# Sixteen expert and feed-forward gates per pair: ScalarE's Silu in place of Tanh and a VectorE step

**Profiler page.** How to read it: one execution, slowest core, us unless ns; L and a number is a source line. 1 busy time by engine, 2 the same in 40 slices (tenths; PEclk the granted TensorE clock), 3 DMA queues, 4 the chain that set the end, 5 groups by cost and what they waited for, 6 DMA issues and landing times. The chain is left out here.

```text
span 1779.9 us, 38609 instructions
## 1 busy us (share of the span) xinstructions
PE 1460.5 (82%) x11601; PEld 1161.2 (65%) x11601; DVE 1322.3 (74%) x2888; ACT 753.6 (42%) x1627; POOL 774.6 (44%) x1324
## 2 busy tenths in 40 slices
PE   2447776888989898989898988989898989895786
PEld 2234554567777676768676867767676767675675
DVE  4668768588888889797888788888889795643343
ACT  1232626353636263635454453536263635241121
POOL 1000051616453545445454635454545444636543
PEclk9767868699989899999999998989999989987798
DMA  6222313164646556564747273646555464743765
GB/s 199 80 89 92 107 62 119 57 221 143 212 141 176 189 159 203 151 203 128 222 134 224 98 237 122 196 148 171 199 159 199 136 220 124 251 135 128 238 215 161
DMA packets 205088, 286.86 MB, mean 161 GB/s; under 512 B 36544, under 2 KB 167872, under 8 KB 200800
## 3 DMA queue, kind: packets, MB, share of 16 engines
q1 hardware_dynamic: 172048, 246.82, 42.1%
q0 software_dynamic: 25824, 27.35, 7.1%
q10 hardware_dynamic: 7088, 11.29, 1.8%
HBM read 211.06 MB, written 66.72 MB: 156 GB/s over the span
## 5 line engine op out<-in xcount | busy, mean ns | idle before, releaser
L941 POOL DMA_INDIRECT out_x<-ys,blk x134 | 223.3, 1666 | 400.2 <-issue 204.7
L1819 PE MATMUL bank<-xs_hi,wring 128*128 128x256 f32 x804 | 264.1, 328 | 34.4 <-DVE arena L1403 14.2
L1459 DVE TENSOR_REDUCE mneg<-bank 128x2 f32<-128x512 f32 (+1 forms) x384 | 236.9, 683 | 34.6 <-PE bank L1702 33.9
L1835 PE MATMUL y_ps<-wring,h 128*128 128x128 f32 (+1 forms) x1608 | 244.1, 296 | 9.6 <-DVE h L1527 7.6
L1835 PEld LDWEIGHTS y_ps<-wring,h 128*128 128x128 f32 (+1 forms) x1608 | 215.5, 203 | 37.0 <-issue 10.7
L1821 PE MATMUL bank<-xs_lo,wring 128*128 128x256 f32 x804 | 235.8, 293 | 3.0 <-issue 2.8
L1820 PE MATMUL bank<-xs_hi,wring 128*128 128x256 f32 x804 | 235.9, 293 | 1.7 <-issue 1.4
L1176 ACT ACTIVATE tt<-bank 128x512 f32<-128x512 f32 x201 | 119.8, 597 | 242.9 <-PE bank L1821 227.5
L1128 ACT ACTIVATE arena<-bank 128x512 f32<-128x512 f32 x384 | 197.7, 610 | 24.0 <-PE bank L1702 16.4
L1819 PEld LDWEIGHTS bank<-xs_hi,wring 128*128 128x128 f32 x804 | 163.1, 203 | 54.3 <-issue 47.7
L804 POOL TENSOR_TENSOR rstd_a<-ve_a,mhalf 128x4 f32<-128x4 f32 x48 | 55.4, 1153 | 305.5 <-DVE ve_a L1338 301.6
(11 more groups left out here) (253 smaller groups left out, 2988.6 us busy)
## 6 DMA issues: line engine op xcount, KB each, us to landing
wring<-w_all SPq DMA_DIRECT2D x201, 640.0 KB
blk<-queue SPq DMA_DIRECT2D x67, 272.0 KB, 8.1
q_stack<-q_rows SPq DMA_DIRECT2D x16, 1024.0 KB
k_stack<-k_rows SPq DMA_DIRECT2D x16, 1024.0 KB
rows<-mod_rows SPq DMA_DIRECT2D x32, 384.0 KB, 4.0
q_rows<-qk_halves SPq DMA_DIRECT2D x48, 256.0 KB
k_rows<-qk_halves SPq DMA_DIRECT2D x48, 256.0 KB
w_all<-wring ACTq DMA_DIRECT2D x4, 1536.0 KB, 6.8
```

The costliest lines, as they stand in the source:

```text
L941: send(g.indirect_dma_start(acc, bass.IndirectOffsetOnAxis(ap=blk[:, b, t, IDCOL:IDCOL + 1].bitcast(I32), axis=0), ys[:, b % 2, t, :], Non ...
L1459: frees(v.tensor_reduce(dst, ps.bank(use)[:].rearrange("p (h k) -> p h k", k=P if name[0] == "A" else S), AX, ALU.max, negate=True), use)
L1819: mm(dst[:, at], w_hi[:, w], xs_hi[:, b % 2, :], start=True, stop=False)
L1835: last = mm(y_ps[:, at:at + P], h32[rows_, u % 3, SLOTS * c + P * t:SLOTS * c + P * (t + 1)], wd[rows_, n, P * c:P * (c + 1)], start=j == ...
```

**Timings so far.**

| what | value |
|---|---|
| time, median of 3 | 1721.34 us |
| span of the profiled execution | 1779.9 us |
| TensorE matmul busy | 1460.5 us (82%) |
| VectorE busy | 1322.3 us (74%) |
| ScalarE busy | 753.6 us (42%) |
| GpSimd busy | 774.6 us (44%) |

**Task.**

```python
# layer 0: fp4-quantised feed-forward, 352 hidden
gate = fp4_linear(x, w_gate)
y = fp4_linear(x, w_up)
h = jax.nn.silu(gate) * y
return fp4_linear(h, w_down)
# layer 1: top 2 of 4 live experts, 704 hidden
h = jax.nn.silu(jnp.einsum('td,edh->teh', xf, w1)) * jnp.einsum('td,edh->teh', xf, w3)
y = jnp.einsum('teh,ehd->ted', h, w2)
out = jnp.einsum('te,ted->td', cw, y)
```

**Patch.** Layer 0's four gates and ten of the twelve expert gates of a turn (all but steps 6 and 11, which lie between exponentials in ScalarE's list) are one `Silu` activation. ScalarE then frees the gate's bank, and VectorE's `gate0` and ten `swish` steps are gone from its list. The two remaining steps keep Tanh and `swish`; their `times` takes on the factor 0.5 that was folded into the stored gate rows. Beside it the first load of a pair (`load1`) moves from the head of a turn of the DMA queue to the end of the turn before, so that one more turn is written out at the front, and the hardware loop has 9 turns in place of 10. TensorE's order is the same.

```diff
+SILU = (0, 1, 2, 3, 4, 5, 7, 8, 9, 10)
+HALVES = tuple(u for u in range(STEPS) if u not in SILU)
-FIRST = 4
-LOOP_AT, LOOPS = 2, 10
+FIRST = 5
+LOOP_AT, LOOPS = 2, 9
...
-USES = [..., (3, "G3", "D", 0, 3, 6), ..., (0, "eg3", "D", 0, 0, 8), (0, "eg4", "D", 2, 0, 9), ...
+USES = [..., (3, "G3", "A", 0, 3, 1), ..., (0, "eg3", "A", 0, 0, 2), (0, "eg4", "A", 2, 0, 3), ...
...
 def sp_order(do):
-    do(4, "load1"), do(0, "read"), do(0, "weights", 0), ...
+    do(0, "read"), do(0, "weights", 0), ...
...
-    do(2, "stack_max"), do(2, "load4"), do(4, "load2")
+    do(2, "stack_max"), do(2, "load4"), do(4, "load2"), do(5, "load1")
...
 def dve_order(do):
-    do(4, "stats1"), do(3, "gate0", 0), do(3, "up0", 0), do(3, "gate0", 1), do(3, "up0", 1), do(3, "quantise_h", 0, 0)
-    do(1, "turn_out", 2), do(0, "swish", 0), do(1, "turn_out", 3), do(0, "times", 0), do(3, "quantise_h", 0, 1)
-    do(0, "swish", 1), do(3, "gate0", 2), do(0, "times", 1), do(0, "swish", 2), do(0, "times", 2), do(3, "quantise_h", 0, 2)
-    do(3, "gate0", 3), do(0, "lift", 1), do(3, "up0", 2), do(0, "weigh_rows", 0), do(3, "up0", 3), do(3, "quantise_h", 1, 0)
-    do(1, "add3"), do(1, "stats4"), do(0, "swish", 3), do(0, "swish", 4), do(0, "times", 3), do(0, "times", 4)
-    do(3, "quantise_h", 1, 1), do(3, "quantise_h", 1, 2), do(0, "lift", 2), do(4, "value0"), do(1, "logits"), do(0, "swish", 5)
+    do(4, "stats1"), do(3, "up0", 0), do(3, "up0", 1), do(3, "quantise_h", 0, 0), do(1, "turn_out", 2)
+    do(1, "turn_out", 3), do(0, "times", 0), do(3, "quantise_h", 0, 1), do(0, "times", 1), do(0, "times", 2)
+    do(3, "quantise_h", 0, 2), do(0, "lift", 1), do(3, "up0", 2), do(0, "weigh_rows", 0), do(3, "up0", 3)
+    do(3, "quantise_h", 1, 0), do(1, "add3"), do(1, "stats4"), do(0, "times", 3), do(0, "times", 4)
+    do(3, "quantise_h", 1, 1), do(3, "quantise_h", 1, 2), do(0, "lift", 2), do(4, "value0"), do(1, "logits")
...
             def gate0(it, t):        # ScalarE
                 before = it if t >= 2 else it.earlier()
                 if before:
                     act.wait_ge(*ps.is_freed(before, f"U{(t + 2) % TILES}"))
                 arrives(it, f"G{t}")
-                send(a(tanh0[:, t % 2, :], ps.bank(f"G{t}")[:, 0:FI], ACT.Tanh, scale=0.5), tanh0_ready)
+                frees(a(silu0[:, t % 2, :], ps.bank(f"G{t}")[:, 0:FI], ACT.Silu), f"G{t}")
...
                 arrives(it, f"eg{u}")
-                send(a(tt[:, u % 2, :], ps.bank(f"eg{u}")[:], ACT.Tanh, scale=0.5), tanh_ready)
+                if u in SILU:
+                    frees(a(tt[:, u % 2, :], ps.bank(f"eg{u}")[:], ACT.Silu), f"eg{u}")
+                else:
+                    send(a(tt[:, u % 2, :], ps.bank(f"eg{u}")[:], ACT.Tanh, scale=0.5), tanh_ready)
...
-            step0(v.tensor_scalar(row_tile[:, 7 * P:8 * P], row_tile[:, 7 * P:8 * P], 0.5, None, ALU.mult))
...
-            def gate0(it, t):        # VectorE
-                own(it, tanh0_ready, t + 1)
-
-                frees(v.scalar_tensor_tensor(tanh0[:, t % 2, :], tanh0[:, t % 2, :], 1.0, ps.bank(f"G{t}")[:, 0:FI],
-                                             ALU.add, ALU.mult), f"G{t}")
-
             def up0(it, t):
                 arrives(it, f"U{t}")
                 done(it, f"G{t}")
-                frees(v.scalar_tensor_tensor(hid[:, FI * t:FI * (t + 1)], tanh0[:, t % 2, :], 0.5, ps.bank(f"U{t}")[:, 0:FI],
-                                             ALU.mult, ALU.mult), f"U{t}")
+                frees(v.tensor_tensor(hid[:, FI * t:FI * (t + 1)], silu0[:, t % 2, :], ps.bank(f"U{t}")[:, 0:FI], ALU.mult), f"U{t}")
```

More of the change, by code:

```diff
@@ L76 @@
 PROBS = 3 * GROUPS
+SILU = (0, 1, 2, 3, 4, 5, 7, 8, 9, 10)
+HALVES = tuple(u for u in range(STEPS) if u not in SILU)
 WEIGHS = 4
-FIRST = 4
-LOOP_AT, LOOPS = 2, 10
+FIRST = 5
+LOOP_AT, LOOPS = 2, 9
 MOE = ("gate", "up", "down", "swish", "times", "weights", "read", "blocks", "table", "lift", "weigh_rows", "add_rows")
-USES = [(1, "AT", "A", 4, 2, 30), (0, "eu1", "D", 5, 0, 4), (0, "eu2", "D", 6, 0, 6), (3, "U2", "D", 2, 3, 7),
[28 rows of a table removed]
-def sp_order(do):
[L120 to L124, removed]
+USES = [(1, "AT", "A", 4, 2, 30), (0, "eu1", "D", 5, 0, 2), (0, "eu2", "D", 6, 0, 3), (3, "U2", "D", 2, 3, 3),
[30 rows of a table added]
+def sp_order(do):
+    do(0, "read"), do(0, "weights", 0), do(0, "blocks", 0), do(0, "weights", 1), do(0, "weights", 2), do(0, "weights", 3)
+    do(2, "store_q"), do(0, "weights", 4), do(0, "blocks", 1), do(2, "store_k"), do(1, "turn_att"), do(0, "weights", 5)
+    do(0, "blocks", 2), do(2, "stack"), do(0, "weights", 6), do(0, "weights", 7), do(1, "store3"), do(0, "blocks", 3)
+    do(0, "weights", 8), do(2, "stack_v"), do(0, "weights", 9), do(0, "weights", 10), do(2, "load3"), do(0, "weights", 11)
+    do(2, "stack_max"), do(2, "load4"), do(4, "load2"), do(5, "load1")
 def pool_order(do):
@@ L133, in act_order @@
 def act_order(do):
[L135 to L143, removed]
@@ L146, in dve_order @@
-def dve_order(do):
-    do(4, "stats1"), do(3, "gate0", 0), do(3, "up0", 0), do(3, "gate0", 1), do(3, "up0", 1), do(3, "quantise_h", 0, 0)
-    do(1, "turn_out", 2), do(0, "swish", 0), do(1, "turn_out", 3), do(0, "times", 0), do(3, "quantise_h", 0, 1)
-    do(0, "swish", 1), do(3, "gate0", 2), do(0, "times", 1), do(0, "swish", 2), do(0, "times", 2), do(3, "quantise_h", 0, 2)
-    do(3, "gate0", 3), do(0, "lift", 1), do(3, "up0", 2), do(0, "weigh_rows", 0), do(3, "up0", 3), do(3, "quantise_h", 1, 0)
-    do(1, "add3"), do(1, "stats4"), do(0, "swish", 3), do(0, "swish", 4), do(0, "times", 3), do(0, "times", 4)
-    do(3, "quantise_h", 1, 1), do(3, "quantise_h", 1, 2), do(0, "lift", 2), do(4, "value0"), do(1, "logits"), do(0, "swish", 5)
+    do(0, "gate", 2), do(0, "lift", 1), do(3, "gate0", 3), do(4, "norm1"), do(4, "turn1"), do(0, "gate", 3)
@@ new lines, in act_order @@
+    do(2, "value1"), do(0, "gate", 4), do(1, "norm4"), do(0, "gate", 5), do(4, "query0"), do(4, "key0"), do(0, "lift", 2)
+    do(1, "turn4"), do(1, "logits"), do(3, "turn_h", 0), do(3, "turn_h", 1), do(4, "scores0", 0), do(0, "gate", 6)
+    do(2, "carry"), do(1, "ranks_out"), do(3, "turn_h", 2), do(3, "turn_h", 3), do(2, "turn_max"), do(4, "scores0", 1)
+    do(0, "gate", 7), do(0, "lift", 3), do(4, "probs0", 0), do(4, "probs0", 1), do(0, "gate", 8), do(0, "gate", 9)
+    do(3, "norm3"), do(0, "gate", 10), do(3, "turn3"), do(2, "rows", 0), do(2, "rows", 1), do(2, "rows", 2)
@@ new lines, in act_order @@
+    do(0, "gate", 11), do(4, "norm2"), do(2, "weigh", 0), do(2, "rows", 3), do(2, "weigh", 1), do(2, "rows", 4)
+    do(2, "rows", 5), do(3, "key1"), do(3, "query1"), do(4, "turn2"), do(1, "lift", 0), do(2, "weigh", 2)
+    do(4, "gate0", 0), do(4, "gate0", 1), do(2, "weigh", 3), do(1, "gate", 0), do(1, "gate", 1), do(4, "gate0", 2)
+    do(2, "turn_att")
+def dve_order(do):
+    do(4, "stats1"), do(3, "up0", 0), do(3, "up0", 1), do(3, "quantise_h", 0, 0), do(1, "turn_out", 2)
[3 more added lines that the diff above has]
+    do(3, "quantise_h", 1, 1), do(3, "quantise_h", 1, 2), do(0, "lift", 2), do(4, "value0"), do(1, "logits")
@@ L154, in dve_order @@
     do(0, "times", 5), do(4, "scores0", 0), do(2, "maxima", 0), do(2, "maxima", 1), do(0, "swish", 6), do(2, "maxima", 2)
     do(0, "times", 6), do(2, "maxima", 3), do(2, "maxima", 4), do(2, "maxima", 5), do(4, "scores0", 1), do(3, "down0")
-    do(2, "turn_max"), do(3, "stats3"), do(0, "lift", 3), do(0, "weigh_rows", 1), do(0, "swish", 7), do(0, "times", 7)
-    do(0, "swish", 8), do(0, "times", 8), do(0, "swish", 9), do(4, "out0"), do(0, "times", 9), do(0, "swish", 10)
-    do(4, "stats2"), do(0, "weigh_rows", 2), do(2, "cover", 0), do(0, "times", 10), do(0, "swish", 11), do(0, "times", 11)
@@ L159, in dve_order @@
-    do(4, "modulate2"), do(4, "quantise_x", 0), do(2, "turn_out", 0), do(4, "quantise_x", 1), do(4, "quantise_x", 2)
-    do(2, "cover", 1), do(2, "turn_out", 1), do(3, "key1"), do(3, "query1"), do(1, "lift", 0), do(0, "weigh_rows", 3)
+    do(2, "turn_max"), do(3, "stats3"), do(0, "lift", 3), do(0, "weigh_rows", 1), do(0, "times", 7), do(0, "times", 8)
+    do(4, "out0"), do(0, "times", 9), do(4, "stats2"), do(0, "weigh_rows", 2), do(2, "cover", 0), do(0, "times", 10)
+    do(0, "swish", 11), do(0, "times", 11), do(4, "modulate2"), do(4, "quantise_x", 0), do(2, "turn_out", 0)
@@ L163, in pe_order @@
+    do(4, "quantise_x", 1), do(4, "quantise_x", 2), do(2, "cover", 1), do(2, "turn_out", 1), do(3, "key1"), do(3, "query1")
+    do(1, "lift", 0), do(0, "weigh_rows", 3)
 def pe_order(do):
     do(1, "turn_att"), do(0, "up", 1), do(0, "up", 2), do(0, "down", 0), do(3, "up0", 2), do(3, "up0", 3), do(0, "lift", 1)
-    do(3, "gate0", 3), do(0, "down", 1), do(0, "down", 2), do(4, "turn1"), do(2, "value1"), do(4, "value0"), do(0, "gate", 3)
-    do(0, "gate", 4), do(0, "up", 3), do(4, "key0"), do(0, "up", 4), do(0, "gate", 5), do(0, "lift", 2), do(4, "query0")
@@ L168, in pe_order @@
```

(45 more changed lines are left out.)

**Predicted.** TensorE sets the pace in the loop, waiting on VectorE at turn heads. Net 4.5 us a turn (nearly all of 5.7, less about 1 for table loads) over some 14 turns: 1721 - 63 = 1658 us, range 1605 to 1705.

**Outcome.** Faster: a run takes 1.5% less time than it did.

The changed kernel takes 1698.2 us (1694.6 to 1699.7, 4 runs) against 1723.3 us for the kernel before: a ratio of 0.985, 95% interval 0.983 to 0.988. It is faster by 25 us; 63 us were forecast. The direction holds, the size does not. Of the sixteen gates of a pair fourteen are now a Silu, and two keep Tanh.

What follows compares the result with a forecast made beforehand.

Steps and rivals of the forecast that it cites:

- TensorE waits on VectorE in the head of each turn: Head of each turn: TensorE's three largest waits end on VectorE, together 5.7 us a turn of about 97 us.
- some 5.5 us in each of 14 turns: Ahead of the lift with the largest wait: five swish and four gate steps leave VectorE, 5.5 us of the 5.7.
- VectorE's list runs there without a gap: Head of the turn: VectorE, never idle, holds back the banks of expert products, values and first score masks.
- The number and the length of the table loads: ScalarE's Silu/Exp switches: four loads a turn at 1283 ns, 5.1 us a turn, some 82 us in 16 turns.
- What they give back: Row exponentials and first gates start late through table loads; about 1 us a turn lost, ScalarE being idle half the time.
- The strongest way to the slower side: All four table loads fall on TensorE's path, equal waits replace VectorE's: 1803 us; chance of slower by over 0.5%: 0.08.
- The moved first load of a pair and the shorter loop: DMA queue and hardware loop: the moved load and shorter loop were expected to bring little.

**Why the forecast had the right direction and the wrong size.**

The main cause of the measured outcome: taking ten expert gate steps and four layer 0 gate steps of a turn from VectorE gains 73 us, and the new loads of ScalarE's function table give 52 us of it back, most of that by one of the four in a turn. With Tanh in the place of every Silu, the same instructions without the loads, the kernel took 1646.0 us; with the loads it takes 1698.2 us, so they cost 52 us. With a small Exp put ahead of expert gate 10, so that the load before the row exponentials moves to where ScalarE stands idle, and as many loads in all, it took 1658.5 us. That kernel has a Tanh at expert gate 10; with this Tanh alone and the load where it was, it took 1704.0 us. So the place of that one load is worth 46 us, or 40 us against the changed kernel's 1698.2 us.

- That TensorE waits on VectorE in the head of each turn, and that the change takes these waits away, was right. Three waits of together 5.7 us a turn shrank to 0.7 us, and the relief measured by itself is 73 us: 1718.9 us with only the moved load and the shorter loop, 1646.0 us with VectorE's steps gone as well and no table loads. The forecast had some 5.5 us in each of 14 turns, 77 us; the loop turn went from 91.4 to 85.8 us (the run without loads, loop heads at 529.03 and 872.34 us, four turns).
- That VectorE's list runs there without a gap was not right, and that 77 and 73 us lie so close is in part luck. At the head of a loop turn VectorE stands still for 2.5 to 3.0 us, waiting for nothing that the profile shows. One of the three waits, 1.4 to 1.8 us a turn at an expert gate, comes only in turns with this halt, and with only the moved load and the shorter loop a turn without it took 88.4 us, the one ahead of it 91.4 us. In the changed kernel the halt is gone. An estimate from these rows is that 8 x 3.0 = 24 of the 73 us go with the halt, which the forecast did not see, and the other 49 with the steps that it counted.
- That the profiled execution of the kernel before, at 1779.9 us, stood for the timed ones was not right for its length: a second profile spans 1720.0 us with turns of 91.4 us, not 95.6 as in the first (the forecast took 97). The waits on which the sum rests were the same in both, so this did no harm to it.
- The number and the length of the table loads were right: four a full turn, 63 in all, 1283 ns each.
- What they give back was the step that failed. The forecast let the loads cost about 1 us a turn, 14 us in all, since ScalarE is idle for half of the time; they cost 52 us, 3.3 us in each of 16 pairs. The idle half is an average. Before the logits and layer 0's first gate the load is hidden or nearly so: with those two alone the kernel took 1650.5 us, 4.5 us above none. Before the row exponentials, a place that the forecast had named, ScalarE has no idle time, and TensorE needs the bank that they read: it waits 1.2 us in each turn. This wait alone is close to the 1 us of the forecast; what follows it was left out.
- That a wait costs only its own length was assumed and not said. Behind these 1.2 us the granted clock falls. In twelve turns the 14 us around it had 0.76 eight times and 0.88 four times of full speed; in the kernel before at the same place, without the loads, and with the load moved, they had 1.00. The matmul work lost is an estimated 14 x 0.24 = 3.4 us or 14 x 0.12 = 1.7 us, 2.8 us in the mean. With the wait itself, 12 x (1.2 + 2.8) = 48 us, close to the 40 to 46 us that moving the load gives back.
- The strongest way to the slower side, all four loads on TensorE's path, did not come about: two of the four hide. The load before expert gate 7 was not tried alone; it costs at most some 1658.5 - 1650.5 = 8 us, the difference between the kernel with the moved load and the one with neither that load nor gate 7's.
- The moved first load of a pair and the shorter loop were put at little; alone they give 1718.9 us, a gain of about 5 us. 73 + 5 - 52 = 26 us, the 25 measured.

ScalarE's list at the point that failed, changed kernel, in order of time:

```profile
781.27 0.60 ACT L1180 ACTIVATE tt<-bank 128x512 f32<-128x512 f32 x1 [1.97 <-PE bank L1824]
781.76 1.33 ACT L1089 ACTIVATE arena<-bank,mp 128x256 f32<-128x256 f32 x2
783.11 1.28 ACT L1131 ACT_TABLE_LOAD   x1
784.40 4.03 ACT L1131 ACTIVATE arena<-bank 128x512 f32<-128x512 f32 x8
```

The load stands between two activations with no gap, while 1.97 us of idle time lie just ahead, before gate 10. The Trainium skill, in "ScalarE: Activation LUTs", section "Table sets: the hidden batching unit", asks to batch activations by table set; the trace agrees that Exp and Tanh need no switch (the kernel before has one load in the whole run). The Trainium skill, in the same page's section "What ACT_TABLE_LOAD costs", gives 1283 ns for the load, which the trace shows, and a drain beside it, 2.66 us for a switch; here the next exponential starts 0.01 us after the load, so the measured price on ScalarE is 1.3 us.

The clock's part: behind the wait, eight down products take 2.37 us in place of the 1.35 of the run without loads, and four masks 1.04 in place of 0.61. The granted clock of that stretch of the changed kernel (width, TensorE busy, clock, DMA share, GB/s):

```profile
787.00:792.00 5.00, 5.00 (x27) 0.50 0.25 50
```

This is the lower of the two levels, 1.2 GHz in place of 2.4, and the mean of 0.76 over 14 us is a mixture in time of 0.50 and 1.00. The Trainium skill, "TensorE: Matmul & The Clock Gate", section "Part 1: The HAM clock gate", has these two levels; the trace agrees.

**What to carry to other kernels.**

A table load is priced by where it stands: look in the engine's list, in order of time, whether idle time lies ahead of it and who waits for the activation behind it; one load here was worth 40 to 46 us and two others under 5 us together. Where a function switch can't be avoided, put a small activation of the next table into the idle time ahead of it. When TensorE is nearly full, count with each new wait also the half-speed stretch that may follow it.

**What had not been expected.**

- A wait of only 1.2 us, with TensorE busy for 95% of the loop, brings the clock down for several microseconds: at a mean of 0.76 over 14 us, half speed lasts 14 x 0.24 / 0.5 = 6.7 us. The kernel before has such a stretch as well, behind its wait of 2.7 us at the masks, so a part of what its waits cost was the clock too. Not every wait is followed by one: the 30 us ahead of it, with two waits of 1.4 us, ran at full clock. Both stretches in the second profile of that kernel, in the same columns:

```profile
638.00:668.00 30.00, 24.72 (x174) 1.00 0.81 255
670.58:684.58 14.00, 13.79 (x105) 0.76 0.34 111
```

- Tanh ran on the table that Silu had loaded: with gate 10 alone a Tanh, the load stayed before the row exponentials.
- In the kernel before VectorE stands still for 2.5 to 3.0 us at the head of a loop turn, waiting for nothing that the profile shows. In the changed kernel that halt is gone. The same two instructions of VectorE, first before, then after:

```profile
633.87 0.41 DVE L1515 TENSOR_TENSOR ys<-y_ps,blk 128x256 f32<-128x256 f32 x1
636.83 0.17 DVE L1343 COPY mp<-modt 128x4 f32 x1 [2.54 <-issue]
```

```profile
631.12 0.42 DVE L1514 TENSOR_TENSOR ys<-y_ps,blk 128x256 f32<-128x256 f32 x1
631.62 0.17 DVE L1349 COPY mp<-modt 128x4 f32 x1
```

The instruction queue q14 moved 85 packets before and 44 after, so VectorE's shorter list may no longer be fetched anew in each turn; this cause is not shown. No run took the halt away by itself: the 24 us put down to it above are an estimate from turns with it and without.
